# Attention scores of a fused graph-attention and FFN kernel: one head at a time on its own 32 rows

## What was changed

Each head's scores are taken by a matmul of its own over the 32 partitions of that head, straight from the staged keys. A tile's scores are 72 matmuls with 32 rows, 64 weight columns and 64 moving columns (3 chunks, 3 terms, 4 heads, 2 graphs), where they were 18 with 128 rows, 64 weight columns and 256 moving columns. Head i of each chunk writes bank 2 + i, so each tile's scores take banks 2 to 5, and those of tile t wait until VectorE has read those of tile t - 1. The spread keys, their 4 transfers per tile, their buffer and the memset of it on GpSimd are gone.

```diff
-        kB = sb("kB", [P, 2, 2 * KC, HQ, P], F16)
...
+        S_BANK = 2
...
-        POOL_SETUP = 7
+        POOL_SETUP = 6
...
-            def spread_k(t):
-
-                for i in range(HQ):
-                    q = slice(HD * i, HD * i + HD)
-                    sp.dma_start(kB[q, t % 2, :, i, :],
-                                 k_stage[q, :, :, t * P:(t + 1) * P].rearrange("p h c n -> p (h c) n"))\
-                      .then_inc(s[f"kB_in{t % 2}"], 16)
-
...
             def both(g, feed, more):
-                sp.wait_ge(s["k_lo"], count(g, KC, KC))
-                spread_k(0)
-                spread_k(1)
                 first = isinstance(g, int) and g == 0
-                for t in range(2, TILES):
-                    if first:
-                        load_w(FFN_1 + t - 2)
-                    sp.wait_ge(s["s_ps"], count(g, TILES, t - 1))
-                    spread_k(t)
+                if first:
+                    load_w(FFN_1)
+                    load_w(FFN_1 + 1)
...
                 pl.memset(vB[:, :, :, :, :], 0.0).then_inc(s["setup_pool"], 1)
-                pl.memset(kB[:, :, :, :, :], 0.0).then_inc(s["setup_pool"], 1)
                 pl.wait_ge(s["params_in"], PARAMS_IN)
                 add_bv(0)
...
                 def shift(t):
                     pr = probs[t]
-                    sp_ = psum[:, 2 + 2 * (t % 2):4 + 2 * (t % 2), :].rearrange("p b n -> p (b n)")
-                    sc = sp_[:, 0:HEADS * NODES].rearrange("p (h n) -> p h n", n=NODES)
+                    sc = psum[:, S_BANK:S_BANK + HQ, 0:KC * NODES].rearrange("p i (c n) -> p c i n", n=NODES)
+                    by_bank = pr.rearrange("p (c i) n -> p c i n", i=HQ)
+                    allowed = mask[:, t, :].unsqueeze(1).unsqueeze(1).to_broadcast([P, KC, HQ, NODES])
                     dve.wait_ge(s["s_ps"], count(g, TILES, t + 1))
-                    dve.tensor_tensor(pr, sc, mask[:, t, :].unsqueeze(1).to_broadcast([P, HEADS, NODES]),
-                                      ALU.add).then_inc(s["s_read"], 1)
+                    dve.tensor_tensor(by_bank, sc, allowed, ALU.add).then_inc(s["s_read"], 1)
...
                     if t == 0:
                         pe.wait_ge(s["q_lo"], count(g, KC, KC))
-                    if t >= 2:
-                        pe.wait_ge(s["s_read"], count(g, TILES, t - 1))
-                    pe.wait_ge(s[f"kB_in{t % 2}"], count(g, 128, 64 * (t // 2 + 1)))
+                    if t >= 1:
+                        pe.wait_ge(s["s_read"], count(g, TILES, t))
                     for c in range(KC):
                         for n, (a, k) in enumerate(((0, 0), (0, 1), (1, 0))):
-                            for b in range(2):
-                                own = slice(b * NODES, (b + 1) * NODES)
-                                tok = slice(t * P + b * NODES, t * P + (b + 1) * NODES)
-                                o = psum[b * NODES:(b + 1) * NODES, 2 + 2 * (t % 2) + c // 2,
-                                         (c % 2) * 256:(c % 2) * 256 + 256]
-                                last = pe.matmul(o, qT[a][:, c, tok], kB[:, t % 2, k * KC + c, :, own],
-                                                 start=(n == 0), stop=(n == 2))
+                            for i in range(HQ):
+                                for b in range(2):
+                                    head = slice(HD * i, HD * i + HD)
+                                    tok = slice(t * P + b * NODES, t * P + (b + 1) * NODES)
+                                    o = psum[b * NODES:(b + 1) * NODES, S_BANK + i, c * NODES:(c + 1) * NODES]
+                                    last = pe.matmul(o, qT[a][head, c, tok], k_stage[head, k, c, tok],
+                                                     start=(n == 0), stop=(n == 2))
                     last.then_inc(s["s_ps"], 1)
```

More of the change, by code:

```diff
@@ L263, in gnn_ffn_kernel @@
             f1_bias_set rows_in bm_rows same_set ident_set
-            x_in adj_in_ stats1 norm1 y_ready t1_ps yT_hi yT_lo k_ps k_hi k_lo kB_in0 kB_in1 v_ps v_hi v_lo vB_in0 vB_in1
+            x_in adj_in_ stats1 norm1 y_ready t1_ps yT_hi yT_lo k_ps k_hi k_lo v_ps v_hi v_lo vB_in0 vB_in1
             q_ps q_hi q_lo mask0_set ones_set xbv_set qB_clear p2z_clear adj_used s_ps s_read p_shift p_exp
@@ L505, in _ @@
             pl.memset(minus_half[:, :], -0.5).then_inc(s["setup_pool"], 1)
-            pl.wait_ge(s["setup_pool"], POOL_SETUP - 2)
+            pl.wait_ge(s["setup_pool"], POOL_SETUP - 1)
             def norm(buffers, t, g, ready, signal):
```

## The program it belongs to

```python
B, N, D, H = (8, 512, 384, 12)      # defaults; here x is (128, 64, 384), HD = 32
q = _split_heads(input_graph @ Wq + bq)
k = _split_heads(input_graph @ Wk + bk)
v = _split_heads(input_graph @ Wv + bv)
scores = jnp.einsum('bhqd,bhkd->bhqk', q, k) / jnp.sqrt(jnp.asarray(HD, input_graph.dtype))
adj_e = adj[:, None, :, :]
scores = scores + beta * adj_e
scores = jnp.where(adj_e > 0, scores, jnp.asarray(-9000000000000000.0, scores.dtype))
probs = jax.nn.softmax(scores, axis=-1)
out = jnp.einsum('bhqk,bhkd->bhqd', probs, v)
...
x = x + _L0_gnn_ref(_layernorm(x, axis=-1), ...)
x = x + _L0_ffn_ref(_layernorm(x, axis=-1), ...)
```

## Baseline

| | |
|---|---|
| time, median of 3 | 1892.63 us (1892.57 to 1893.94) |
| the profiled execution's own time | 1891.48 us |
| its span in the profile | 1889.4 us |
| PE (TensorE matmul) busy | 1814.5 us, 96% |
| DVE busy | 1148.1 us, 61% |
| ACT busy | 919.8 us, 49% |
| POOL busy | 731.9 us, 39% |
| mean granted TensorE clock | 0.984 |

### Profiler output for the unedited kernel

How to read it: one execution, slowest core, us unless ns; L and a number is a source line. 1 busy time by engine, 2 the same in 40 slices (tenths; PEclk the granted TensorE clock), 3 DMA queues, 4 the chain that set the end, 5 groups by cost and what they waited for, 6 DMA issues and landing times.

```text
span 1889.4 us, 39524 instructions
## 1 busy us (share of the span) xinstructions
PE 1814.5 (96%) x14801; PEld 1095.9 (58%) x14801; DVE 1148.1 (61%) x3191; ACT 919.8 (49%) x1665; POOL 731.9 (39%) x992
## 2 busy tenths in 40 slices
PE   6789999999999999999999999999999999999989
PEld 3465655656566565655656565565656656565554
DVE  6765765747566574765747566574766647476550
ACT  3536455454554545455454545545355454545532
POOL 4324435334342433435343343433344343443512
PEclk9879999999999999999999999999999999999989
DMA  5311111011111101111011111101111110111000
GB/s 170 86 39 26 38 36 33 23 27 33 32 38 27 38 14 32 38 36 33 24 26 33 32 38 32 37 15 30 35 36 35 28 22 31 32 38 34 15 14 17
DMA packets 124013, 66.12 MB, mean 35 GB/s; under 512 B 100666, under 2 KB 123796, under 8 KB 123796
## 3 DMA queue, kind: packets, MB, share of 16 engines
q1 hardware_dynamic: 123796, 63.20, 13.8%
HBM read 25.01 MB, written 12.58 MB: 20 GB/s over the span
## 4 chain that ended last, share of the span: by engine, by line
PE 69%; DVE 17%; issue 5%; POOL 4%; ACT 2%; DMA 2%; SPq 1%; POOLq 0%; DVEq 0%; ACTq 0%
PE psum L1276 42%; PE psum L1342 10%; PE psum L1569 4%; PE psum L1442 4%; POOL x L577 3%; PE psum L1284 2%; DVE bn L914 2%; DVE space_g L1083 2%; PE psum L1558 2%; POOL rstd L513 1%; PE psum L1611 1%; DMA vB<-space_v 1%; DVE space_q_lo L1034 1%; PE psum L1467 1%; PE psum L1602 1%
## 5 line engine op out<-in xcount | busy, mean ns | idle before, releaser
L521 POOL TENSOR_TENSOR hT_lo<-space_g,hT_hi 128x512 f16<-128x512 f32 x192 | 222.3, 1158 | 386.6 <-ACT hT_hi L659 386.6
L1276 PE MATMUL psum<-space_n,w_hi 128*128 128x512 f16 x1152 | 345.1, 381 | 1.9 <-DVE space_n L935 1.6
L1342 PE MATMUL psum<-w_hi,hT_lo 128*128 128x384 f16 x768 | 251.3, 327 | 0.0
L1342 PE MATMUL psum<-w_hi,hT_hi 128*128 128x384 f16 x768 | 251.2, 327 | 0.0
L1342 PE MATMUL psum<-w_lo,hT_hi 128*128 128x384 f16 x768 | 251.2, 327 | 0.0
L513 POOL TENSOR_TENSOR rstd<-ve,minus_half 128x1 f32<-128x1 f32 (+1 forms) x192 | 116.1, 605 | 311.0 <-DVE neg_mean L923 308.9
L658 ACT ACTIVATE space_g<-psum,vecs 128x512 f32<-128x512 f32 x192 | 132.0, 688 | 196.3 <-PE psum L1276 196.1
L1276 PE MATMUL psum<-space_n,w_lo 128*128 128x512 f16 x576 | 219.2, 381 | 0.0
L1276 PEld LDWEIGHTS psum<-space_n,w_hi 128*128 128x128 f16 x1152 | 107.6, 98 | 138.0 <-issue 17.3
L1008 DVE TENSOR_TENSOR space_u<-psum,space_u 128x768 f16<-128x768 f32 x64 | 60.8, 950 | 158.1 <-ACT space_u L719 158.1
L998 DVE TENSOR_TENSOR space_p<-psum,mask 128x768 f32<-128x768 f32 x64 | 61.3, 958 | 151.0 <-PE psum L1442 151.0
(11 more groups left out here) (247 smaller groups left out, 4173.3 us busy)
## 6 DMA issues: line engine op xcount, KB each, us to landing
vB<-space_v SPq DMA_DIRECT2D x256, 49.5 KB, 2.0
xin<-x_dram SPq DMA_DIRECT2D x16, 768.0 KB, 4.7
kB<-space_k SPq DMA_DIRECT2D x256, 48.0 KB, 2.2
out_dram<-resid SPq DMA_DIRECT2D x64, 192.0 KB, 1.9
hT_hi<-L_ffn_W_dram SPq DMA_DIRECT2D x4, 576.0 KB, 4.2
adj_in<-adj_dram SPq DMA_DIRECT2D x16, 128.0 KB, 4.5
hT_lo<-L_ffn_W_dram SPq DMA_DIRECT2D x3, 576.0 KB, 4.0
hT_hi<-L_gnn_Wv_dram SPq DMA_DIRECT2D x1, 576.0 KB, 5.9
```

The lines of the kernel that those rows point to most:

```text
L521: pl.tensor_tensor(hT[1][:, m, :], gel[m % 2][:, :], hT[0][:, m, :], ALU.subtract)\
L1276: last = pe.matmul(o, lhs(k, a), rhs(k, b), start=(n == 0), stop=(n == total_ - 1))
L1342: last = pe.matmul(bank(6 + t % 2, width=D), hT[a][:, m, t * P:(t + 1) * P], w_2[b][:, m, :], start=(n == 0), stop=(n == 3 * HC - 1))
```

## Forecast, written ahead of the run

The prediction took TensorE to set the pace at the scores: 19 us saved there plus 5 us from the memset and group 1's wait make 24 us, so 1868 us, between 1844 and 1912 us.

## Timing with the edit

The edit saved 1.3% of the run time.

The kernel takes 1867.94 us (median of 4 runs, 1867.1 to 1868.8) where the kernel before takes 1892.6 us (4 runs, 1891.86 to 1893.94): a ratio of 0.9874, with a 95% interval of 0.9862 to 0.9887. The profiled execution took 1867.25 us, with a span of 1865.1 us against 1889.4 us, 24.3 us less.

The account below looks back on a forecast made before the run.

Parts of the forecast that it names:

- The main cause: At the scores TensorE sets the pace, 1.10 us a tile, paid 64 times (70 us); up to eight small matmuls run side by side.
- The size of a tile's scores: 72 small matmuls on TensorE: 0.8 us a tile likeliest, so 0.3 x 64 = 19 us saved.
- a bound of 0.45 us: A tile's scores if one strip needs a pair's 40 ns and eight matmuls go through in that time: about 0.45 us.
- one of 1.5 us: A tile's scores if the engine needs 20 ns to start each of the 72 matmuls: 1.5 us.
- the prediction's slower case of 1913 us: Instruction starts bound the scores: 72 at 20 ns add 0.4 us to each of 64 tiles, 26 us; slower had chance 0.25.
- the busy count of the weighing's first tenth of a microsecond: Weighing's start: 4 matmuls and 6 weight loads begin within 0.06 us, 6 ns each; at that rate 72 pairs take 0.86 us.
- 64 tiles: Count of tiles at which every saving or loss in the scores was taken to go straight into the end.
- The start: Removed memset and group 1's wait for the spread keys: some 2 us and another 3 us saved, 5 us in all.
- the memset: kB's 5.22 us memset on GpSimd goes; small VectorE operations on the chain stand 3.5 us during it; some 2 us saved.
- the wait for the spread keys in group 1: Scores wait there for 2.18 us of landing and the issues before it: another 3 us saved; elsewhere that wait is hidden.
- 19 + 5 = 24 us: Whole predicted saving: 19 us from the scores of 64 tiles plus 5 us at the start and in group 1.

## Review

### Why the prediction was right, and which of its terms were not

**The main cause, right.** The prediction said that TensorE sets the pace at the scores, that what they take is paid tile by tile, and that strips of rows would run side by side. Each tile's scores fell from 1.10 to 0.70 us on the chain, with nothing waited for around them: 0.40 us on 60 tiles, 24.0 us of a span that became 24.3 us shorter. TensorE's waits did not shrink: 24.8 us between 150 and 1700 us before, 25.0 us after. And with the transfers and the memset put back, unread, the kernel took 1867.68 us.

That matmuls on different rows run side by side is shown by order alone. With the same 72 matmuls taken head by head, so that neighbours share 32 rows, the scores took 0.96 us and the kernel 1887.77 us. Pairs on one strip of rows started 32 ns apart there, and it was the next head, on other rows, that started without waiting. So even the 0.96 us holds some of the gain: 36 pairs one after the other at 32 ns would take an estimated 1.15 us, with some 0.1 us behind them, more than the 1.10 us of the 18 wide matmuls. By that estimate small matmuls save nothing unless neighbours are on different rows. The wide ones started 0.11 us a pair, little more than the 0.107 us that 256 columns take at 2.4 GHz, and a tile had 9 such pairs plus about 0.1 us before the FFN block started.

**The size of a tile's scores, a little off.** The prediction took 0.8 us, between a bound of 0.45 us, if only a strip's own step of 40 ns counts, and one of 1.5 us, if every matmul needs 20 ns to start. It was 0.70 us. Each bound had something of the truth. The first 24 matmuls went at 4.6 ns each, near the 4 ns that eight side by side in every 32 ns would give. Later ones started 8.3 ns apart, and this pace did not come from the strips or the columns: doubling the columns added 0.06 us to a tile, and putting only four strips side by side added nothing. So a pace of starts is the limit, as the prediction's slower case of 1913 us supposed, but at 8.3 ns with the weight load and not at 20.

Both bounds came from one misreading. The weighing of the values (36 matmuls of 66 columns, two side by side) takes 0.78 us in the chain, and the prediction divided it by 36:

```profile
868.44 0.76 PE L1467 MATMUL psum<-vB,space_u 128*64 128x66 f16 x36 [0.25 <-DVE space_u L1008]
```

The 0.76 us ends with the last matmul, and a single one of these lasts 0.19 to 0.22 us. From the first pair's start to the last one's it is some 0.57 us, 17 steps of about 33 ns. That is the same step as that of the pairs over 32 rows, a strip's step and not a price for starting, so the weighing says nothing about how fast starts can follow on other rows. The row that pointed nearer was the busy count of the weighing's first tenth of a microsecond, 6 ns an instruction, which gives 0.86 us; that it came near is in part luck, as it was taken from a start, where things go faster than later. The term came to 24.0 us, not 19 us. The slower case, 1913 us, lay just outside the prediction's own range, 1844 to 1912 us, though a slower kernel had a chance of 0.25.

**Also counted: 64 tiles, where 60 pay.** In group 0 there are no FFN blocks between the scores, and VectorE's three passes set the pace. The waits of TensorE between 36 and 60 us, before the change and after it (engine, line, what it waited for: us in total, times, longest us):

```profile
PE psum L1442 <- DMA kB<-space_k: 3.2, 1, 3.2
PE psum L1442 <- DVE space_p L998: 2.8, 1, 2.8
```

```profile
PE psum L1427 <- DVE space_p L985: 7.0, 3, 3.1
```

6.0 us of waiting became 7.0 us: the wait for the spread keys is gone there, and waits for VectorE to read the single set of banks took its place. From the first tile's scores to the last one's it is 9.53 us before (43.81 to 53.34 us) and 9.52 us after (42.63 to 52.15 us). The shorter scores of those four tiles bring nothing.

**The start, too large: 5 us predicted, 1.3 us measured.** Two of those were to come from the memset, which held VectorE up, and three from the wait for the spread keys in group 1. Before, a memset of 5.22 us ran from 16.91 us and small VectorE operations beside it stood for 3.5 us. The timeline of the start after the change:

```profile
13.98 3.02 POOL L548 MEMSET vB<- 128x3168 f16 x1
...
16.94 3.09 DVE L891 TENSOR_TENSOR w_qk_lo<-hT_hi,w_qk_hi 128x384 f16<-128x384 f32 x3
16.97 4.87 POOL L536 TENSOR_TENSOR xin<-xin,bv_bc 128x384 f32<-128x384 f32 x4
```

GpSimd goes from one memset straight to its four additions, and they now stand beside VectorE's split of the weights, which takes 3.09 us for three where it took 1.49 us. Part of what the memset gave back was taken by what moved up. Net, group 0's first scores start 1.2 us earlier (42.63 us against 43.81 us), which is nearly all of the 1.3 us. With the spread keys put back unread, the small VectorE operations stood for 3.6 us again, and the scores of group 1 began at 160.68 us; without them, in four kernels, at 157.6 to 159.75 us. In group 1 the wait itself was nearly hidden. TensorE's timeline before the change:

```profile
159.52 0.38 PE L1276 MATMUL psum<-space_n,w_lo 128*128 128x512 f16 x1
160.39 0.41 PE L1442 MATMUL psum<-kB,space_q_hi 128*64 128x256 f16 x4 [0.49 <-DMA kB<-space_k]
```

It had FFN matmuls to work on until then and stood idle for 0.49 us. The prediction read 2.18 us of landing and the issues before it from the chain as if TensorE had waited through all of it. A row of the chain names what ended last; how long the engine stood is read from its idle time.

**The clock, not in the sum.** In the profiled runs the mean granted clock was 0.984 before and 0.981 after. Between the scores of group 1 and those of group 15, 14 x 1.6 = 22.4 us should be gone and 19.8 are. Starts of the scores in the chain after the change, group 2 to 3, and group 6 to 7:

```profile
269.90 0.70 PE psum L1427 x72
...
382.47 0.70 PE psum L1427 x72
```

```profile
717.45 0.70 PE psum L1427 x72
...
828.20 0.70 PE psum L1427 x72
```

The first stretch is 112.57 us, the second 110.75 us. Busy time by stretch at the same point of both groups (stretch, length, busy us and count of each engine, granted clock):

```profile
330.00:336.00 6.00, 5.35 (x47) 4.16 (x47) 3.48 (x18) 1.54 (x7) 2.70 (x6) 0.72 0.09 33
```

```profile
777.00:783.00 6.00, 5.36 (x59) 4.17 (x59) 4.31 (x20) 1.83 (x8) 2.70 (x6) 1.00 0.09 33
```

In group 2 the clock fell to the lower of its two levels (1.2 and 2.4 GHz) for part of the stretch, with the same busy time. After the change 5 of these 14 groups took 111.7 to 112.6 us and the other nine 110.75 to 111.05 us; before, three took 113.2 to 113.9 us and the others 112.3 to 112.7 us. Over those 14 groups some 3 us are missing from the gain (22.4 - 19.8 = 2.6 us), for which the clock is the likely source; behind the last group's scores the clock was 0.97 against 0.95, which is the likely source of the 1.6 us that this part gained beyond its scores.

So 19 + 5 = 24 us came out right as a sum of two terms that missed by about as much: the scores gave 5 us more and the start 3.7 us less, and the clock took some 3 us in the middle and gave 1.6 us at the end. The mechanism was right; that the total met the measured time to 0.1 us was luck.

### What to carry to other kernels

Small matmuls with few rows pay where neighbours in program order stand on different strips of 32 rows: put the strip in the innermost loop, as order alone was worth 0.26 of 0.96 us here. In every order tried each strip also wrote a bank of its own, so the two were not separated. With four strips side by side the pace of starts, 8.3 ns, is already the limit. Packing more of them brought nothing, and twice the columns in each cost only 0.06 us a tile; so fewer and wider matmuls look like the next step, which was not tried. Divide a run of matmuls by their number only from start to start, as the last one's own length belongs to none of the others. And take the worth of a removed transfer from the idle time of the engine that waits for it, not from its length in the chain: 53248 packets came back without a measurable cost.

### What the runs showed of the hardware

**The pace of small matmuls.** 72 matmuls with 32 rows, 64 weight columns and 64 moving columns took 0.70 us, 9.7 ns each on average, whether four or eight of them could stand side by side. With eight, the first 24 went at 4.6 ns each and later ones at 8.3 ns. They took 0.96 us head by head, with pairs of one head 32 ns apart and heads overlapping, and 0.76 us with 128 moving columns.

The Trainium skill, "TensorEngine Tiling (Array Packing)", section Performance Considerations, gives about 60 cycles of overhead for each matmul and advises against tiling along a dimension that is already small. At 2.4 GHz that would be an estimated 25 ns each, 1.8 us a tile. The runs disagree, at 0.70 us: the measurement decides. Its section Restrictions and Gotchas says that different row tiles write to different PSUM banks; the change lays its heads out so, and no run here shows what happens otherwise.

The Trainium skill, "TensorE: Matmul & The Clock Gate", section "Part 3: Packing small matmuls — row/col tiling", adds about 4 ns for each further tile that starts beside the others. For a stream of 72 that would be an estimated 0.3 us plus one matmul's length. The trace agrees for the first 24, at 4.6 ns each; the 8.3 ns of the later ones is twice that step.

**The clock differs between kernels that differ only in the scores.** The mean granted clock was 0.978 to 0.981 in the changed kernel, 0.984 to 0.985 with twice the columns in the scores, which was 2.6 us faster, and 0.971 to 0.979 head by head. Runs of one kernel differ almost as much: with the spread keys put back it was 0.979 to 0.984, and the times went with it, from 1872.64 to 1863.16 us. So a cause in the scores is not shown. In the steady groups looked at, the falls came at one stage, some 60 us behind the scores. TensorE's timeline before the fall in group 2 after the change, and in it:

```profile
328.10 2.75 PE L1520 MATMUL psum<-Z,space_n 128*128 128x22 f32 x24
...
332.48 0.25 PE L1262 MATMUL psum<-gat_hi,w_q_hi 128*128 128x80 f16 x1 [0.65 <-DVE gat_lo L1114]
...
334.91 0.53 PE L1262 MATMUL psum<-w_m_hi,pool_lo 128*104 128x384 f16 x1
335.23 0.53 PE L1262 MATMUL psum<-w_m_hi,pool_hi 128*104 128x384 f16 x1
```

The engine had done 24 matmuls of 22 columns and a few of 384 and then stood idle for 0.65 us. After that, matmuls of 384 columns start 0.32 us apart, twice the 0.16 us at the full clock. In group 7 the same stage kept the full clock. What decides how often it falls is not shown by these runs.
